# A graph network on one core: an equal-pair product moved one group back, and the edge-weight loads of the last layer moved to SyncE

**Profiler page.** How to read it: one execution, slowest core, us unless ns; L and a number is a source line. 1 busy time by engine, 2 the same in 40 slices (tenths; PEclk the granted TensorE clock), 3 DMA queues, 4 the chain that set the end, 5 groups by cost and what they waited for, 6 DMA issues and landing times.

```text
span 2334.0 us, 27747 instructions
## 1 busy us (share of the span) xinstructions
PE 2162.4 (93%) x9972; PEld 1194.9 (51%) x9973; DVE 998.0 (43%) x2800; ACT 769.6 (33%) x1417; POOL 667.6 (29%) x495
## 2 busy tenths in 40 slices
PE   5899788998799995998999999999999999999998
PEld 3444387555545553454445544565445554455545
DVE  8688889999744464341121111212121211112303
ACT  2677587989723332221111111111111111012300
POOL 3000000001144443433444343433444344441000
PEclk9999956999999997999999999999999999999999
DMA  6200091444311113233222322223222322126583
GB/s 179 79 8 8 12 304 46 152 154 172 142 10 1 28 23 98 45 72 69 27 38 42 74 34 45 36 44 81 23 36 44 77 31 36 18 29 186 209 329 134
DMA packets 185931, 185.25 MB, mean 79 GB/s; under 512 B 110527, under 2 KB 172819, under 8 KB 181854
## 3 DMA queue, kind: packets, MB, share of 16 engines
q1 hardware_dynamic: 119772, 136.69, 18.7%
q0 software_dynamic: 56752, 1.28, 7.3%
q10 hardware_dynamic: 9281, 45.63, 5.2%
HBM read 100.38 MB, written 83.17 MB: 79 GB/s over the span
## 4 chain that ended last, share of the span: by engine, by line
DMA 49%; PE 7%; issue 4%; DVE 0%; ACT 0%; ACTq 0%; DVEq 0%; POOLq 0%
DMA WT<-lists 48%; PE banks L1881 6%; PE banks L1839 1%; PE banks L1900 0%; DMA lists<-scatD 0%; PE banks L1848 0%; PE banks L1856 0%; PE banks L1864 0%; DVE big L2121 0%; DVE big L2114 0%; ACT big L2004 0%; ACT big L1990 0%; DVE big L2084 0%; DVE big L170 0%; DVE big L171 0%
## 5 line engine op out<-in xcount | busy, mean ns | idle before, releaser
L894 POOL DMA_INDIRECT WT<-lists x321 | 496.9, 1548 | 722.4 <-DMA WT<-lists 714.5
L1761 PE MATMUL banks<-big,room 125*128 125x500 f16 (+1 forms) x3150 | 608.1, 354 | 20.4 <-DMA room<-hnD 16.1
L1761 PEld LDWEIGHTS banks<-big,room 125*128 125x128 f16 x3150 | 306.9, 98 | 311.8 <-DMA room<-hnD 16.8
L1786 PE MATMUL banks<-aT,V 128*128 128x500 f32 (+1 forms) x756 | 296.5, 539 | 3.0 <-DVE HN L2063 3.0
L1786 PE MATMUL banks<-H,U 128*128 128x500 f32 (+1 forms) x732 | 292.5, 540 | 1.2 <-issue 1.2
L1786 PEld LDWEIGHTS banks<-aT,V 128*128 128x128 f32 x756 | 143.4, 190 | 144.7 <-issue 97.0
L2051 DVE SCALAR_TENSOR_TENSOR HN<-banks,bh,HN 128x500 f32<-128x500 f32 (+1 forms) x70 | 47.8, 683 | 371.0 <-ACT HN L1959 346.5
L1786 PEld LDWEIGHTS banks<-H,U 128*128 128x128 f32 x732 | 137.3, 190 | 126.3 <-issue 91.0
L1959 ACT ACTIVATE HN<-banks,bs 128x500 f32<-128x500 f32 (+1 forms) x70 | 44.3, 632 | 374.4 <-PE banks L1786 374.4
L1169 PE MATMUL banks<-room,work 125*128 125x500 f32 (+1 forms) x350 | 154.9, 555 | 9.8 <-ACT room L1094 6.4
L894 POOL DMA_INDIRECT WT<-work x70 | 108.8, 1555 | 142.3 <-DMA WT<-work 139.0
(11 more groups left out here) (308 smaller groups left out, 2434.8 us busy)
## 6 DMA issues: line engine op xcount, KB each, us to landing
big<-WT ACTq DMA_DIRECT2D x25, 1562.5 KB, 7.5
WT<-zero SPq DMA_DIRECT2D x39, 980.0 KB, 9.2
hTD<-HN SPq DMA_DIRECT2D x40, 250.0 KB, 2.2
hnD<-stg SPq DMA_DIRECT2D x32, 250.0 KB
room<-hnD SPq DMA_DIRECT2D x4, 2000.0 KB
H<-hTD SPq DMA_DIRECT2D x16, 500.0 KB, 4.9
work<-xhD SPq DMA_DIRECT2D x28, 250.0 KB
hTD<-HN SPq DMA_DIRECT2D x30, 187.5 KB, 2.2
```

Of the source, the lines that this page charges most:

```text
L894: nc.gpsimd.indirect_dma_start(out=WT, out_offset=bass.IndirectOffsetOnAxis(ap=lists[:, 0, t - first:t - first + 1], axis=0), in_=lists[:, ...
L1761: last = nc.tensor.matmul(SUMS[s % 2][half][:, 0:wid(ch)], rows_, A[:, j, cols(ch)], start=(j == 0 and part == 0), stop=(j == T - 1 and pa ...
L1786: last = nc.tensor.matmul(PS[bank][:, 0:w], wt_[:, kt, g:g + 128], v[:, kt, 0:w], start=(n == 0), stop=(n == len(terms) - 1))
```

**Timings so far.**

| | before |
|---|---|
| median of three runs | 2334.31 us |
| profiled execution, its own time | 2335.8 us |
| its span | 2334.0 us |
| granted TensorE clock, mean share of full speed | 0.959 |
| TensorE matmuls busy | 2162.4 us (93%) |
| VectorE busy | 998.0 us (43%) |
| ScalarE busy | 769.6 us (33%) |
| GpSimd busy | 667.6 us (29%) |
| 220 to 260 us (count stage): TensorE / VectorE / ScalarE busy | 37.34 / 35.55 / 29.63 us of 40 |
| one edge-weight load (x25) | 1562.5 KB, 7.5 us to landing |

**Task.**

```python
edge_index = jnp.stack([src, dst])
h = jnp.maximum(_layernorm(x), 0.0)
x = x + attention(h, src, dst)             # softmax over the edges of a node
h = jnp.maximum(_layernorm(x), 0.0)
x = x + convolutions(h, edge_index)        # 3 layers, degree-normalized
h = jnp.maximum(_layernorm(x), 0.0)
x = x + recurrent(h, edge_index)           # 5 gated steps, then 2 dense layers
h = jnp.maximum(_layernorm(x), 0.0)
agg = segment_sum(edge_weight[:, None] * h[src], dst)
x = x + leaky_relu((agg + h) @ W1.T + b1 + agg * h @ W2.T + b2, 0.2)
```

**Change tried.** In the count stage `merge` runs three groups behind its batch instead of two. In the last layer SyncE issues the loads of WT, behind the last of its loads for the dense layers, and it is SyncE that waits for the scatter; before, ScalarE waited for it ahead of the dense layers and issued the loads between its activations, and those beyond the fifth behind its last copy. The turn of chunk 4, which stood at the end of the dense layers, goes behind tile 0, and those of chunks 5 and 6 behind tiles 1 and 2 (before: 0 and 2).

```diff
-        BEHIND = 2
+        BEHIND = 3
...
+        weights = WT.rearrange("n o -> (n o)")
+        edge_rows = lambda j: weights[j * P * N:(j * P + 128) * N].rearrange("(p n) -> p n", n=N)
...
                     dense(ch)
+                sp.wait_ge(scat_sems[1], 16 * ET)
+                for j in range(T):
+                    if j >= RING:
+                        sp.wait_ge(w_used, j - RING + 1)
+                    sp.dma_start(wt[:, j % RING, :], edge_rows(j)).then_inc(w_in[j % RING], 16)
                 for ch in range(SC):
                     sp.wait_ge(o_r, ch + 1)
...
-                    if 3 <= i <= SC:
+                    if 3 <= i < SC:
                         turned(i - 3)
...
                 for j in range(JOINT):
                     tile(j)
-                    if j == 0:
-                        turned(SC - 2)
-                    if j == 2:
-                        turned(SC - 1)
+                    if j < 3:
+                        turned(SC - 3 + j)
...
                 act.wait_ge(dense_in, 64)
-                act.wait_ge(scat_sems[1], 16 * ET)
-                weights = WT.rearrange("n o -> (n o)")
-
-                def load(j):
-                    i = j % RING
-                    act.dma_start(wt[:, i, :], weights[j * P * N:(j * P + 128) * N].rearrange("(p n) -> p n", n=N)).then_inc(w_in[i], 16)
...
-                        if i <= RING:
-                            load(i - 1)
...
                 copy3(SC - 1)
-                for j in range(RING, T):
-                    act.wait_ge(w_used, j - RING + 1)
-                    load(j)
```

**Forecast.** The prediction took TensorE and VectorE to pace each other in the count stage, with every later stage following it. Gains of 9 + 1.8 + 0.15, about 11 us, gave 2323.3 us, between 2317 and 2331.

**Outcome.** Change in run time: -0.84%.

The changed kernel took 2316.17 us (median of four runs, 2314.39 to 2317.59) against 2334.12 us for the kernel before in the same comparison (four runs, 2333.68 to 2341.23): a ratio of 0.9916, 95% interval 0.9895 to 0.9936, so 18 us less.

What follows compares the result with a forecast made beforehand.

Steps and rivals of the forecast that it cites:

- forecast as 9 us: Count stage: equal-pair product one group further behind its batch regains most of TensorE's 12.5 us idle; 9 us, all on the path.
- The forecast loss of some gain to two shared mask buffers: Count stage: some of the 12.5 us comes back as copy waits, as three group times of ScalarE work share two buffers.
- the slower kernel feared from it: Count stage: ScalarE waits in each of 98 batches, passing 0.25 us on to TensorE; about 2357 us; chance of slower 0.04.
- Little is to be won: Last layer: ScalarE waited for the scatter until 2142.5 us, but TensorE lost only 0.15 us to it.
- forecast as 1.8 us: Last product: with the turn behind tile 0, the back turn needs only a residual; tile 0 starts near 2182.0, not 2183.8.
- The loads: Edge-weight loads, issued later on SyncE: five at 7.5 us land by 2167 to 2197, ahead of tile 4; nothing lost.

**Why the prediction was wrong in size.**

The direction was right, and so were the two places looked at; the sum was 11 us where 18 us came, with one term too small by 6.6 us, one that was read as nothing and was not, and one of 1.8 us that didn't come.

- **The main cause is the count stage.** With the equal-pair product (`merge`) moved to three groups behind its batch, and nothing else, the kernel took 2324.34 us against 2338.22 us (ratio 0.9936, 0.9911 to 0.9962), and the loop that builds the count matrix took 176.0 us, against 191.4 us in the kernel before. The mechanism was forecast rightly: the product no longer waits for ScalarE's mask (12.5 us of TensorE's idle time before, 0.0 after).
- **Its size, forecast as 9 us, was 15.6 us.** The step that failed took TensorE's idle time ahead of the product, 12.5 us, for the most that could come back, and then took some off. But VectorE paced the loop as soon as TensorE stopped holding it up: in 40 us of the loop it was busy for 35.59 us before and for 39.16 us after. So VectorE's own idle time was the term to use: 19.3 us of the loop before and 4.1 us after, a fall of 15.2 us. VectorE's busy time hardly moved (172.1 us and 171.7 us). The forecast had read 18.4 us of this idle time, and did not price by it. TensorE's idle record was not the price: over the loop its whole idle time fell by 6.7 us, and its busy time by 8.9 us, from 174.7 us to 165.9 us, at the same instructions, while recorded weight loading rose from 88.4 us to 97.7 us. Why its busy time fell is not shown.
- **The forecast loss of some gain to two shared mask buffers** didn't come, and neither did the slower kernel feared from it: at three groups ScalarE waited 0.0 us for a buffer. Four groups behind, where twelve batches did wait for one, the loop still took 176.4 us.
- **"Little is to be won" at ScalarE's wait for the scatter,** the series of DMAs that fills the table of edge weights, failed. The 0.15 us that TensorE lost was one execution's price. ScalarE waited for the last scatter ahead of the two dense layers; in that execution it landed 9.0 us after the first product of these layers began, against 10.2 us that their first two (wide) products take, and ScalarE needs 1.25 us before TensorE can go on. With the product alone moved it landed after 11.7 us, and TensorE stood for 2.81 us. Single scatters land 2.9 to 11.5 us after issue, 321 of them in series. With the changed kernel's last activation on ScalarE moved forward, the last scatter was issued only 14.8 us after that first product began; the wait stood on SyncE, and no engine lost time by it. On ScalarE this wait would have cost nearly 9 us, an estimate: 14.8 us and the shortest landing of 2.9 us, less 9.0 us.
- **What that wait was worth** shows in the spread of the runs and in the medians. The kernels whose ScalarE waits for the scatter spread over 12.9 to 17.8 us in sets of 8 to 17 runs; those in which SyncE waits lie within 4.6 us in sets of 4 to 10. At three groups the kernels with the wait on SyncE (turns as before) and on ScalarE (turns as after) had medians of 2317.09 us and 2326.33 us in the same comparison, 9.2 us apart; their ratios, 0.9903 (0.9879 to 0.9926) and 0.9941 (0.9919 to 0.9962), overlap a little at their ends. With the product at two groups, the wait, the loads and the turns moved, the median fell by 5.1 us, with an interval that just reaches 1 (0.9966 to 1.0001). The loads of the table moved to SyncE together with the wait, and no run separates the two; but with the loads left on ScalarE and the scatter in time, the first tile of the last product began as early as in the changed kernel (50.1 us after the first wide product), and no tile waited for a load. So the wait is very likely the second cause, worth some 5 to 9 us of median. That late scatters make each long run was not seen in a trace, since only one execution of each kernel has one.
- **The turn of chunk 4, moved behind the first tile and forecast as 1.8 us,** gave next to nothing: the first tile of the last product (tile 0) starts 50.1 us after the first wide product, and started after 50.2 us before. The step that failed had the last product of the dense layers, which turns the rows back, wait for VectorE's residual alone. It also waits for ScalarE's last narrow activation, which stands behind a normalization and a copy in ScalarE's order; with that activation ahead of them tile 0 started after 48.2 us. Turns moved without the wait and the loads left the kernel where the product alone had it (2326.33 us and 2324.34 us).
- **The loads were judged rightly.** They start 25 us after the first wide product, and no tile waits. A load took 7.5 us to land from either queue. That agrees with the Trainium skill ("Trainium Kernel Development and Optimization", Key Constraints), by which DMAs issued from the SyncE, ScalarE and GpSimd queues run on the same 16 DMA engines, so that issuing from several only saves time of issue. What was gained by SyncE here goes with its wait, not with its issue.
- **The range** of 2317 to 2331 us missed by 0.8 us. Its lower end left room for 17 us in all, and the count loop alone gave 15.6 us. How near the miss was is partly luck: the four runs of the kernel before have a median of 2334.12 us, but in two larger sets of 17 and 14 runs its medians were 2338.22 and 2340.32 us. Beside the latter, the kernel with the product, the wait and the loads moved, and the turns as before, was 23.2 us faster, so the whole change may be worth more than 18 us.

**What to carry to other kernels.**

When two engines pace each other, price the removal of a stall by the idle time of the engine that will pace the loop afterwards, and not by that of the engine that shows the stall. A wait that ends just in time in one trace is not free: set its slack against the spread of what it waits for, above all where that is a long series of DMAs, and put it on an engine whose order holds nothing urgent behind it. Before crediting a turn moved out of the way, follow every operand of what stands behind it to its engine's order.

**What the runs showed of the hardware that was not expected.**

- An accumulating scatter of 128 elements is a record of 1.55 us on GpSimd, but lands 2.9 to 11.5 us after its issue (median 3.0). The Trainium skill ("Perfetto Trace Analysis", DMA Instruction — SWDGE (GPSIMD)) says that such a record ends when the descriptors are written and not when the data has moved; the two figures agree with it.
- Ahead of the first tile of the last product (tile 0) TensorE was idle for 2.25 us in the changed kernel and 2.24 us in the one with its last layer alone. The granted clock fell to 0.50 behind that gap in the first, where tile 0 took 6.64 us, and stayed at 1.00 in the second, where it took 5.42 us. In all, seven traces have an idle gap of 1.86 to 2.25 us there: the clock fell to 0.50 behind it in three, where tile 0 took 6.64 to 7.00 us, and stayed at 1.00 in four, where it took 5.42 us. With a gap of 0.66 us it stayed at 1.00. What decides between the two wasn't found; it cost 1.2 to 1.6 us.
